# Attention and mixture of experts: routing four sequences at a time, by comparisons

### Which function is being tuned?

```python
x = x + attention(layernorm(x))      # 32 sequences x 256 tokens x 128; 8 heads of 8; causal
x = x + moe(layernorm(x))

# in moe: D, H, E, TOPK = 128, 512, 8, 2
probs = sigmoid(flat @ router_w.T)
scores, idx = top_k(probs, TOPK)
w = scores / (sum(scores, axis=-1, keepdims=True) + 1e-06)
comb = zeros((T, E)).at[arange(T)[:, None], idx].add(w)
h = relu(einsum('td,edh->teh', flat, ew1) + eb1)
eo = einsum('teh,eho->teo', h, ew2) + eb2
routed = einsum('teo,te->to', eo, comb)
return shared(normed) + routed
```

### Which lines change?

Routing is done for four sequences (eight tiles) at once, in every fourth round. The maximum and the index search are replaced by a maximum over the eight experts, a comparison with it, a product with a falling number per expert and a second maximum, done once for each choice. Its 15 steps are spread over two rounds, between VectorE's other work. The buffers of the routing and z hold four sequences, in two copies each; GpSimd sends 16 tiles of rows in a row, and `z_high` waits for the sends of two groups before. The running count of picks is carried from group to group, and the ranks take nine matmuls per group in place of two per sequence. All rounds of all engines are written out, with no loop. There are two more rounds at the end.

```diff
-        z = [sb(f"z{u}", [P, TPS, ROW]) for u in range(2)]
+        z = [sb(f"z{u}", [P, GT, ROW]) for u in range(2)]
...
+    GS = 4
+    GT = GS * TPS
...
-        ROUNDS = NSEQ + LAST_STEP
+        ROUNDS = NSEQ + 9
+        CHOOSE_ROUND = GS + 5
+        RANK_ROUND = CHOOSE_ROUND + 1
...
-            for i in range(FIRST):
-                peeled(i)
+            for i in range(ROUNDS):
+                in_round(i)
...
-            with eng.Fori(FIRST, NSEQ - 1, 2) as r:
-                for v in range(2):
-                    body(lambda k: [(r + (v - k), (v - k) % 2)])
...
             def z_high(s, u):
-                wait(act, rows_sent[u], in_turn(s, u, 16 * TPS * TOPK) - 16 * TPS * TOPK)
-                wait(act, zT_psum, s - 1)
+                wait(act, rows_sent[s // GS % 2], s // GS // 2 * 16 * GT * TOPK)
                 act.wait_ge(z_done, s + 1)
...
-            def body(at):
-                for s, u in at(6):
-                    for n in range(TPS * TOPK):
-                        send(s, u, n)
-            rounds(pool, body)
+            for g in range(GROUPS):
+                for n in range(GT * TOPK):
+                    send(g, g % 2, n)
...
+            def first_of_equals(g, u, k, part):
+                left = pr if k == 0 else pr_left
+                done = g * ROUTE_STEPS + 2 + 6 * k
+                dve.wait_ge(route_step, done + part)
+                spread = (P, GT, E)
+                if part == 0:
+                    nc.vector.reduce_max(top[:, :, k], left[:, :, :], AX.X).then_inc(route_step, 1)
                 if part == 1:
+                    nc.vector.tensor_tensor(equal[:, k, :, :], left[:, :, :], top[:, :, k:k + 1].broadcast_to(spread), ALU.is_equal).then_inc(route_step, 1)
+                if part == 2:
+                    nc.vector.tensor_tensor(ordered[:, k, :, :], equal[:, k, :, :], from_last[:, :].unsqueeze(1).broadcast_to(spread), ALU.mult).then_inc(route_step, 1)
+                if part == 3:
+                    nc.vector.reduce_max(place[:, :, k], ordered[:, k, :, :], AX.X).then_inc(route_step, 1)
+                if part == 4:
+                    nc.vector.tensor_tensor(chosen[u][:, :, k, :], ordered[:, k, :, :], place[:, :, k:k + 1].broadcast_to(spread), ALU.is_equal).then_inc(route_step, 1)
...
-                    for t in range(TPS):
-                        nc.vector.max_index(topi[:, t, :], top[:, t, :], pr[:, t, :])
...
             def body(at, group):
                 for s, u in at(4):
                     qk_low(s)
-                for s, u in at(7):
-                    choose(s, u, 8)
+                for g, u in group(RANK_ROUND + 2):
+                    number(g, u, 1)
                 for s, u in at(6):
                     centre_f(s)
...
-                for s, u in at(7):
-                    number(s, u, 3)
-                    number(s, u, 4)
+                for g, u in group(RANK_ROUND + 2):
+                    number(g, u, 4)
+                for g, u in group(CHOOSE_ROUND + 1):
+                    choose(g, u, 11)
...
-                for s, u in at(6):
-                    choose(s, u, 3)
-                    choose(s, u, 4)
-                    choose(s, u, 5)
-                    choose(s, u, 6)
+                for g, u in group(CHOOSE_ROUND):
+                    for part in (3, 4, 5, 6):
+                        choose(g, u, part)
+                for g, u in group(CHOOSE_ROUND + 1):
+                    choose(g, u, 15)
                 for s, u in at(5):
                     residual(s)
```

More of the change, by code:

```diff
@@ L51, in preln_attention_moe @@
     SLOTS = TOPK * TOKENS // BLK + E
+    GS = 4
+    GT = GS * TPS
+    GROUPS = NSEQ // GS
     ctx = ExitStack()
@@ L66, in preln_attention_moe @@
         ident16 = sb("ident16", [P, P], fp16)
-        expert_no = sb("expert_no", [P, E])
+        from_last = sb("from_last", [P, E])
         lnw_sb, lnb_sb, nw_sb = sb("lnw_sb", [P, 1]), sb("lnb_sb", [P, 1]), sb("nw_sb", [P, 1])
@@ L109, in preln_attention_moe @@
         zf = sb("zf", [P, TPS, D])
-        z = [sb(f"z{u}", [P, TPS, ROW]) for u in range(2)]
+        z = [sb(f"z{u}", [P, GT, ROW]) for u in range(2)]
         nT = [sb(f"nT{u}", [P, 2, SEQ], fp16) for u in range(2)]
[L113 to L125, removed]
+        el = [sb(f"el{u}", [P, GT, E]) for u in range(2)]
+        den, pr, pr_left = (sb(n, [P, GT, E]) for n in ("den", "pr", "pr_left"))
+        top, place = sb("top", [P, GT, TOPK]), sb("place", [P, GT, TOPK])
+        equal, ordered = sb("equal", [P, TOPK, GT, E]), sb("ordered", [P, TOPK, GT, E])
+        wsum, rw = sb("wsum", [P, GT]), sb("rw", [P, GT])
+        chosen = [sb(f"chosen{u}", [P, GT, TOPK, E]) for u in range(2)]
+        picks = [sb(f"picks{u}", [P, GT, E], fp16) for u in range(2)]
+        carry = [sb(f"carry{u}", [P, E], fp16) for u in range(2)]
+        group_sum = sb("group_sum", [P, E])
+        rank, rank_k = sb("rank", [P, GT, E]), sb("rank_k", [P, GT, TOPK, E])
+        row_f = sb("row_f", [P, GT, TOPK])
+        row_u = [sb(f"row_u{u}", [P, GT, TOPK], u32) for u in range(2)]
         fill_row = sb("fill_row", [P, E], i32)
@@ L170, in preln_attention_moe @@
         nT_kept = [sem("nT_kept0"), sem("nT_kept1")]
-        route_step, pick_step, picks_done, rank_psum, rank_read, rank_step, rows_done = sems("route_step pick_step picks_done rank_psum rank_read rank_step rows_done")
+        route_step, el_read, z_marked, picks_done, carry_step, carry_done, rank_psum, rank_read, rank_step, rows_done = sems("route_step el_read z_marked picks_done carry_step carry_done rank_psum rank_read rank_step rows_done")
         rows_sent = [sem("rows_sent0"), sem("rows_sent1")]
-        total_done, total_psum, table_step, table_done, filled = sems("total_done total_psum table_step table_done filled")
+        total_psum, table_step, table_done, filled = sems("total_psum table_step table_done filled")
         xs_in, w1_got, w2_got, y_out = ([sem(f"{n}{u}") for u in range(2)] for n in ("xs_in", "w1_got", "w2_got", "y_out"))
@@ L177, in preln_attention_moe @@
         ids_kept, dest_step, dest_done, shared_added, gated, acc_step, acc_done, out_sent = sems("ids_kept dest_step dest_done shared_added gated acc_step acc_done out_sent")
-        ROUTE_STEPS, RANK_STEPS = 6, 2
+        ROUTE_STEPS, RANK_STEPS = 14, 2
         def wait(eng, semaphore, value):
@@ L190, in wait_apart, with in_round @@
                 eng.nop(nofuse=True)
-        LAST_STEP = 7
-        FIRST = LAST_STEP + 2 + LAST_STEP % 2
-        ROUNDS = NSEQ + LAST_STEP
+        ROUNDS = NSEQ + 9
+        CHOOSE_ROUND = GS + 5
+        RANK_ROUND = CHOOSE_ROUND + 1
         EARLY = 3
         def rounds(eng, body, split=None, delay=0):
-            def peeled(i):
-                body(lambda k: [(i - k, (i - k) % 2)] if 0 <= i - k < NSEQ else [])
-            for i in range(FIRST):
-                peeled(i)
+            def in_round(i):
+                body(lambda k: [(i - k, (i - k) % 2)] if 0 <= i - k < NSEQ else [],
+                     lambda k: [((i - k) // GS, (i - k) // GS % 2)] if (i - k) % GS == 0 and 0 <= i - k < NSEQ else [])
+            for i in range(ROUNDS):
+                in_round(i)
                 if split is not None and 0 <= i - delay < EARLY:
                     split(i - delay)
-            with eng.Fori(FIRST, NSEQ - 1, 2) as r:
-                for v in range(2):
-                    body(lambda k: [(r + (v - k), (v - k) % 2)])
-            for i in range(NSEQ, ROUNDS):
-                peeled(i)
         def through(eng, semaphore, s, per=1):
@@ L269, in wait_got, with group_rows @@
             eng.wait_ge(got_in[v], (b // GOT + 1) * per if isinstance(b, int) else b * (per // GOT) + (per - v * (per // GOT)))
+        def group_rows(buf, s):
+            return buf[s // GS % 2][:, s % GS * TPS:(s % GS + 1) * TPS, :]
         def row_parts(buf):
@@ L296, in keep_transposed, with body @@
                 sp.dma_start(nT_all[:, bass.ds(s, 1), :, :].rearrange("p s h n -> p (s h) n"), nT[u][:, :, :]).then_inc(nT_kept[u], 16)
-            def body(at):
+            def body(at, group):
                 for s, u in at(0):
@@ L381, in _ @@
             for u in range(2):
-                sp.wait_ge(rows_sent[u], 16 * TPS * TOPK * (NSEQ // 2))
+                sp.wait_ge(rows_sent[u], 16 * GT * TOPK * (GROUPS // 2))
             sp.wait_ge(filled, 16 * (E + 1))
@@ L431, in qkv @@
                 pe.wait_ge(xnT_done, s + 1)
-                through(pe, rank_read, s - 4)
+                wait(pe, rank_read, (s - RANK_ROUND + 1) // GS + 1)
                 for t in range(TPS):
@@ L505, in z_transposes @@
                 dst = b_bank[:, :].bitcast(fp16)
-                for k, part in enumerate(row_parts(z[u])):
+                for k, part in enumerate(row_parts(group_rows(z, s))):
                     for t in range(TPS):
@@ L518, in route, with ranks, body @@
                 mm.then_inc(logits_psum, 1)
[L520 to L527, removed]
```

(174 more changed lines are left out.)

### What did one profiled run look like?

One profiled execution on the slowest core, in us unless ns is written; L12 is line 12 of the kernel. 1 busy time (PEld: TensorE's weight loads), 2 busy tenths in 40 slices (PEclk: granted clock), 3 DMA queues, 4 the chain that ended last, 5 costly groups with the idle time before them and its releaser, 6 DMA issues.

```text
span 730.5 us, 22753 instructions
## 1 busy us (share of the span) xinstructions
PE 590.9 (81%) x6689; PEld 407.9 (56%) x6689; DVE 559.6 (77%) x2106; ACT 547.3 (75%) x1299; POOL 284.7 (39%) x321
## 2 busy tenths in 40 slices
PE   1798888887888878886699998999999999999000
PEld 0455555555455555553377775777777777777000
DVE  3478888878888878886788885878788788887276
ACT  3688777767787767884699995888878888787154
POOL 2013344333443334344400000666666666776400
PEclk9999999999999999998799999999999999999655
DMA  5101111111111111111662232767766677774499
GB/s 138 51 26 58 53 60 58 51 36 58 59 54 52 43 54 55 39 49 49 190 142 98 97 128 76 191 196 199 197 193 196 195 196 196 196 198 138 131 316 272
DMA packets 92287, 87.30 MB, mean 120 GB/s; under 512 B 9760, under 2 KB 73056, under 8 KB 92256
## 3 DMA queue, kind: packets, MB, share of 16 engines
q1 hardware_dynamic: 83040, 67.91, 33.8%
q0 software_dynamic: 9216, 19.02, 7.2%
HBM read 52.37 MB, written 30.33 MB: 113 GB/s over the span
## 4 chain that ended last, share of the span: by engine, by line
PE 52%; DVE 18%; issue 10%; ACT 8%; SPq 4%; DMA 4%; POOL 2%; DVEq 1%; ACTq 0%; POOLq 0%
PE bank L599 19%; PE bank L590 19%; PE bank L434 3%; PE bank L478 3%; ACT probs L651 3%; PE bank L447 3%; PE bank L580 2%; DVE qk L934 2%; SPq L399 2%; ACT nT L738 2%; DVE bn_f L880 2%; DVE topi L995 2%; DVE qkn L924 1%; DMA got<-out_rows 1%; POOL out_rows L868 1%
## 5 line engine op out<-in xcount | busy, mean ns | idle before, releaser
L868 POOL DMA_INDIRECT out_rows<-y,dest x160 | 156.1, 976 | 170.3 <-DVE y L1130 130.6
L853 POOL DMA_INDIRECT sent_rows<-z,row_u x128 | 124.2, 970 | 229.4 <-DVE row_u L1031 199.9
L1125 DVE TENSOR_TENSOR hT<-hf,hT 128x512 f16<-128x512 f32 x224 | 153.4, 690 | 53.7 <-ACT hT L792 46.3
L791 ACT ACTIVATE hf<-bank,w_in 128x512 f32<-128x512 f32 x160 | 111.9, 700 | 45.5 <-PE bank L590 45.5
L599 PE MATMUL bank<-w_in,hT 128*128 128x128 f16 x1920 | 113.7, 219 | 1.0 <-issue 1.0
L792 ACT ACTIVATE hT<-bank,w_in 128x512 f16<-128x512 f32 x160 | 112.6, 704 | 0.0
L590 PE MATMUL bank<-xsT,w_in 128*128 128x512 f16 x480 | 111.7, 383 | 1.0 <-DVE xsT L1141 1.0
L651 ACT ACTIVATE probs<-bank 128x384 f32<-128x384 f32 x256 | 110.9, 489 | 1.6 <-PE bank L465 1.6
L599 PEld LDWEIGHTS bank<-w_in,hT 128*128 128x128 f16 x1920 | 108.9, 98 | 1.4 <-issue 1.1
L590 PEld LDWEIGHTS bank<-xsT,w_in 128*128 128x128 f16 x480 | 45.6, 99 | 49.5 <-issue 2.1
L478 PE MATMUL bank<-probs,vx 128*32 128x256 f32 x512 | 62.0, 400 | 0.0
(11 more groups left out here) (150 smaller groups left out, 1095.6 us busy)
## 6 DMA issues: line engine op xcount, KB each, us to landing
w_in<-w_parts SPq DMA_DIRECT2D x40, 320.0 KB
xs<-sent_rows SPq DMA_DIRECT2D x40, 260.0 KB
w_in<-w_parts SPq DMA_DIRECT2D x40, 258.0 KB
got<-out_rows SPq DMA_DIRECT2D x32, 256.0 KB, 4.3
x_all<-in_L_attn_x_dram SPq DMA_DIRECT2D x32, 128.0 KB, 2.2
nT_all<-nT SPq DMA_DIRECT2D x32, 128.0 KB
out_dram<-x_all SPq DMA_DIRECT2D x16, 256.0 KB, 4.1
w_parts<-w_in SPq DMA_DIRECT2D x8, 320.0 KB, 2.5
```

Of the source, the lines that this page charges most:

```text
L791: nc.scalar.activation(hf[:, c, :], bank[c][:, :], ACT.Relu, bias=bias)
L853: nc.gpsimd.indirect_dma_start(out=sent_rows, out_offset=bass.IndirectOffsetOnAxis(ap=row_u[u][:, t, k:k + 1], axis=0), in_=z[u][:, t, :], ...
L868: nc.gpsimd.indirect_dma_start(out=out_rows, out_offset=bass.IndirectOffsetOnAxis(ap=dest[u][:, t:t + 1], axis=0), in_=y[u][:, t, :], in_o ...
L1125: nc.vector.tensor_tensor(hT[u][:, 1, c, :], hf[:, c, :], hT[u][:, 0, c, :], ALU.subtract).then_inc(h_low_done, 1)
```

### How long did it take before?

| what | value |
|---|---|
| median of 3 runs | 734.26 us (732.84 to 735.61) |
| the profiled execution | 732.25 us, span 730.5 us |
| PE (matmul) | 590.9 us busy, 81% of the span |
| DVE | 559.6 us, 77%, 2106 instructions |
| ACT | 547.3 us, 75% |
| POOL | 284.7 us, 39%, 321 instructions |
| from 100 to 300 us: PE, DVE, ACT, POOL busy | 165.7, 161.9, 153.9, 76.1 us |
| from 100 to 300 us: granted TensorE clock | 0.98 of full |

### Faster or slower?

The kernel now needs 3.0% more time.

The changed kernel took 756.66 us (median of 4 runs, 755.81 to 757.71) against 734.73 us for the kernel before (4 runs): 1.030 times as long, with an interval of 1.028 to 1.032. The profiled execution took 756.57 us, its span is 754.8 us. The whole difference lies in the rounds: the matmul that closes them, the sum of all picks, began at 353.6 us before and at 378.1 us after, 24.5 us later, and the spans differ by 24.3 us.

A forecast was written before the change was run, and what follows sets the result against it. A loop through all engines, with VectorE's routing on it, was taken to bound attention. Stalls for grouped sends lose 8 to 11 us, a few more by clock; 6 and about 4 are gained: 738 us, range 716 to 756.

The forecast's parts named there:

- the price of the clock: In the attention rounds: a few more us lost, beyond 8 to 11, if TensorE's clock falls in the stalls.
- 8 to 11 us lost in the six groups: Attention rounds: four rounds take about 42.3 us against 41, so 8 to 11 us are lost over six groups.
- 6 gained in the rounds before the first stall: Attention rounds before the first wait for a group's sends: 6 us gained.
- 4 gained in the drain: End of the attention rounds: about 4 us gained where landing sends were waited for, with a longer choosing chain now last.
- The sends: GpSimd's 16 sends per group: 0.95 + 15 x 1.27 + 2.42 = 22.4 us from row numbers to last landing.
- The stall that comes of it: ScalarE's high part waits for all 16 sends: some 6 us of stall per group, 0.9 us of them slack.
- Four rounds: One group's attention rounds: 22.4 + 2.6 - 0.9 + 2 x 9.1 = 42.3 us, against 41 before.
- The round of before: Attention loop of the kernel before: 10.25 us from one start of the low parts of q and k to the next.
- The undisturbed round of the changed kernel: Attention round without stall: 9.1 us instead of 10.25, below which ScalarE's exponentials and TensorE bind.
- The strongest way to the other side: Rounds between stalls run at 8.3 us, clock stays up: 40.7 us per group, 722 us in all; faster given 0.33.

### Why the prediction failed in size

I had forecast 738 us, slower but nearly even, with a range up to 756; the kernel took 756.66 us. The direction and the mechanism held, the sizes did not.

The main cause of the measured time is a wait that the grouping made coarser. GpSimd sends a group's rows by 16 indirect DMAs, 1.27 us apart, and the first write into a copy of the row buffer (ScalarE's high part) waits until all 16 have landed, 22.6 us after the row numbers (each row's place in DRAM) are known; ScalarE is ready for that write some 14 us after them. All engines meet once per round, so all stand. With each sequence waiting only for the four sends that read its own quarter, and nothing else changed, the kernel took 694.1 us instead of 756.7: the wait costs 62.5 us with what hangs on it, and everything else in the change gains 39.4 us against the 733.6 us of the kernel before, run beside it. Of these 39.4 us the written-out rounds, tried alone, give 18.8 (714.7 us); 20.6 are left for the grouped routing.

Point by point:

- The step that failed is the price of the clock. My terms (8 to 11 us lost in the six groups, 6 gained in the rounds before the first stall, 4 gained in the drain, the last rounds, in which the pipeline empties) bring the 734.3 us of before to 732 to 735. The forecast of 738 thus left 3 to 6 us for a fall of TensorE's clock in the stalls, which I had named only as "a few more". In each of the six stalls TensorE was idle for 7.3 to 8.0 us. The granted clock fell to 0.50, that is 1.2 of 2.4 GHz, in that time and stayed there for 10 to 13 us after TensorE's return, while TensorE's work was what the round waited for. The Trainium skill, "TensorE: Matmul & The Clock Gate", Part 1, says that the gate passes either half or all of the pulses and that idleness closes it; the trace agrees, with 0.50 behind the stalls and 1.00 between them. Keeping TensorE busy through the stall with matmuls whose results are overwritten brought the time from 756.7 to 739.3 us. The clock costs 17.4 us, and so 11 to 14 of the miss of 18.7. The trace before had shown the price on a small scale: two of its rounds, with a granted clock of 0.63 to 0.75 in a part of them, took 11.53 us in place of 9.92.
- The sends were sized rightly. I had reckoned 22.4 us from the row numbers to the landing of the last send; the trace shows 22.6 (row numbers at 230.08, high part at 252.68 us). The stall that comes of it, put at some 6 us, is 7.9 to 8.6, mainly because the two rounds before it are shorter than I thought. Four rounds were put at 42.3 us without a loss of clock; with TensorE kept busy through the stall they take 42.0 us. A part of that agreement is luck: with the measured rounds between stalls the same sum gives 41.4.
- The round of before was mis-sized too. I took 10.25 us for every round, which is the longer of the loop's two; they alternate with 9.92, and the 21 rounds from the 11th to the 32nd sequence average 10.08. That alone takes 3.5 us from the comparison. With the clock kept up these rounds lose 14.8 us against before where I had said 8 to 11, and as they ran 33.8.
- The undisturbed round of the changed kernel was put at 9.1 us and is 8.67. Two sources were overlooked. The rounds written out, which I gave nothing, shorten the round of the kernel before from 10.09 (without the two of the fallen clock) to 9.32 us and its time by 18.8 us. In that kernel ten rounds, not nine, stand ahead of the loop; the last of them, with all its work, took 9.34 us and the first of the loop 10.16, so the trace of before held a hint. And TensorE stood 1.8 us a round before the rank matmuls, waiting for VectorE's picks, with ready products of probabilities and values behind them; with those products put ahead, the kernel before took 721.7 instead of 733.6 us. The gains of separate edits overlap and need not add up.
- Gains outside the stalls: 9.8 us were won before the first stall, where I had said 6. In the drain I expected 4 us and nothing came: from the start of the low parts of q and k of the last sequence to the closing matmul it is 25.1 us against 24.6. Of what should have been won there, the waits of ScalarE for landing sends, the kernel before had only 2.2 us, in two waits. The changed drain begins at half clock (353.02 to about 356 us), but with the clock kept up it still takes 24.4 us. The last group's choosing, from the logits' exponentials to the closing matmul, takes 5.0 us (373.07 to 378.11) where a sequence's took 4.1 (349.47 to 353.56).
- The strongest way to the other side was rounds of 8.3 us with the clock up, for 722 us. The rounds between stalls took 8.67 and the clock fell; but with the clock kept up the kernel still took 739.3 us, so the wait alone rules this way out.

Summed over the trace: 9.8 us gained, 33.8 lost, 0.5 lost, which is the 24.5 us by which the closing matmul is later.

### What carries over to other kernels?

When work is grouped to save instructions, look at what the group's buffers make others wait for: a wait for all of a group's DMAs, where the writer needs only the quarter that it overwrites, turned a gain of 39 us into a loss of 23. Give each part that is reused by itself its own semaphore; the Trainium skill, "DMA: Bandwidth & Descriptors", in the section on why a DMA increments its semaphore by 16, warns that a partial count on a shared one doesn't tell which data landed, which no run here shows. Count a stall of TensorE twice, once for the wait and once for the half clock behind it: here 45.2 and 17.4 us for six stalls. And try each part of a change alone: nearly half of this one's gain came from writing the loop out, not from the grouping.

### What did the runs show of the hardware that was not expected?

- The same instructions in a loop of two rounds and written out: 9.92 and 10.25 us in turn against 9.32 us a round, 18.8 us of the whole; some 3 us of that may be the two rounds of the fallen clock, which the trace of the written-out kernel doesn't have. On VectorE one stretch took 4.62 us in the loop and 3.77 us written out, with only 0.30 us of it at the loop's end. What in the loop costs the rest is open.
- Indirect sends of 128 rows of 520 bytes keep their pace in a burst of 16: 0.97 us and 0.30 us between, as in bursts of four. So the length of a burst gains nothing in pace, and the last of the 16 lands 22.6 us after the row numbers.
- 32 matmuls of 512 columns took 7.07 us, and six such blocks in stalls gave back 17.4 us without making the wait longer.
